# Layer 0: the first step of sums of a half behind tile 4, next to a step of values, instead of behind tile 2

## The edit

`SUM_STEPS` names the tiles behind which the two sum steps of a half stand. The first of the two goes from `w == 1` to `w == 3`, where a value step already stands; the second stays at `w == 7`, where a value step stands as well.

```diff
-SUM_STEPS, EVAC_STEPS, DEVAC = (1, 7), (9, 8, 8, 8), (0, 11)
+SUM_STEPS, EVAC_STEPS, DEVAC = (3, 7), (9, 8, 8, 8), (0, 11)
```

## What the kernel has to compute

```python
xn = _layernorm(x)
qs = (xn @ Wq.T).reshape(b, s, H, 2, F)          # H = 8, F = 16
ks_ = (xn @ Wk.T).reshape(b, s, H, 2, F)
vs = (xn @ Wv.T).reshape(b, s, H, DH)            # DH = 32
scores = jnp.einsum('bqhif,bkhif->ibhqk', qs, ks_) * scale
atts = jax.nn.softmax(scores, axis=-1)           # exp(score - max) / sum over the keys
att = atts[0] - diff_weight * atts[1]
o = jnp.einsum('bhqk,bkhe->bqhe', att, vs)
...
```

## Where the time went without the edit

| | |
|---|---|
| median of three runs | 1203.26 us |
| the profiled execution: span | 1204.5 us |
| TensorE matmul busy (PE) | 1161.7 us, 96% |
| VectorE busy (DVE) | 901.2 us, 75% |
| ScalarE busy (ACT) | 677.8 us, 56% |
| GpSimd busy (POOL) | 571.2 us, 47% |
| sum steps (`d_bank`, line 808) | 496 matmuls, 68.7 to 590.8 us |
| the same line, busy | 66.2 us |

### One profiled run, no edit

The page is one execution under the profiler, slowest core; times in us unless marked ns, Lnnn a source line. Parts: engine busy times, 40 slices in busy tenths (PEclk is TensorE's granted clock), DMA queues, the critical chain, the costliest instruction groups (busy, mean ns, idle before and its releaser), DMA issues. The chain is left out here.

```text
span 1204.5 us, 34940 instructions
## 1 busy us (share of the span) xinstructions
PE 1161.7 (96%) x14327; PEld 755.9 (63%) x14327; DVE 901.2 (75%) x1993; ACT 677.8 (56%) x1302; POOL 571.2 (47%) x599
## 2 busy tenths in 40 slices
PE   6999999999999999999989999999999999999997
PEld 5433444444444444443368787878879787887976
DVE  6777887868788887878275967778687767768766
ACT  4357676776777677666643544445344444535453
POOL 2156686776868586777622413232231413223131
PEclk8589999999999999999989999999999999999999
DMA  8445254553525345352240010010101001010100
GB/s 236 105 96 135 70 138 119 116 151 79 143 71 136 104 115 132 93 156 72 71 127 1 4 54 3 12 46 4 54 4 54 4 16 41 4 54 4 36 4 19
DMA packets 57998, 86.80 MB, mean 72 GB/s; under 512 B 8304, under 2 KB 38256, under 8 KB 57840
## 3 DMA queue, kind: packets, MB, share of 16 engines
q1 hardware_dynamic: 57680, 84.31, 26.6%
q10 hardware_dynamic: 160, 0.26, 0.1%
HBM read 50.40 MB, written 33.55 MB: 70 GB/s over the span
## 5 line engine op out<-in xcount | busy, mean ns | idle before, releaser
L1111 DVE TENSOR_REDUCE negmax<-s_bank 128x1 f32<-128x512 f32 x512 | 330.2, 679 | 74.3 <-PE s_bank L759 73.7
L1306 POOL TENSOR_TENSOR room<-room 128x512 f32<-128x512 f32 x248 | 310.9, 1286 | 121.7 <-ACT room L925 121.7
L925 ACT ACTIVATE room<-t_bank 128x512 f32<-128x512 f32 x512 | 284.1, 600 | 84.2 <-PE t_bank L769 80.6
L769 PE MATMUL t_bank<-qst,kst 50*128 50x512 f32 x512 | 202.6, 472 | 6.1 <-ACT room L925 5.7
L759 PE MATMUL s_bank<-kst,qst 48*128 48x512 f32 x512 | 195.6, 475 | 5.1 <-DVE negmax L1111 2.9
L769 PEld LDWEIGHTS t_bank<-qst,kst 50*128 50x128 f32 x512 | 82.1, 189 | 102.1 <-ACT room L925 62.2
L2068 POOL TENSOR_TENSOR win<-rt,apart 128x512 f32<-128x512 f32 x32 | 41.9, 1331 | 211.6 <-DVE rt L1874 211.6
L1598 PE MATMUL pr<-xt_h,win_h 128*128 128x512 f32 x256 | 105.9, 414 | 0.0
L2055 POOL TENSOR_TENSOR ex<-ex,rc 128x256 f32<-128x256 f32 x64 | 41.7, 652 | 130.1 <-DVE rc L1902 130.1
L1598 PE MATMUL pr<-xt_l,win_h 128*128 128x512 f32 x256 | 100.5, 393 | 0.0
L1598 PE MATMUL pr<-xt_h,win_l 128*128 128x512 f32 x256 | 100.5, 393 | 0.0
(11 more groups left out here) (333 smaller groups left out, 2576.2 us busy)
## 6 DMA issues: line engine op xcount, KB each, us to landing
park<-qk_h SPq DMA_DIRECT2D x126, 128.0 KB, 2.4
qst<-park SPq DMA_DIRECT2D x64, 192.0 KB, 3.2
kst<-park SPq DMA_DIRECT2D x64, 192.0 KB, 4.2
park<-qk_l SPq DMA_DIRECT2D x64, 128.0 KB, 2.4
room<-in_x SPq DMA_DIRECT2D x8, 512.0 KB, 5.3
xr<-in_x SPq DMA_DIRECT2D x8, 512.0 KB, 6.0
room<-x SPq DMA_DIRECT2D x8, 512.0 KB, 4.0
out<-so SPq DMA_DIRECT2D x32, 128.0 KB, 1.7
```

The costliest lines, as they stand in the source:

```text
L769: pe.matmul(t_bank[w % 2][:, :], kst[slot][rows, j, c * P:(c + 1) * P], qst[slot][rows, j, :], start=True, stop=True).then_inc(m.t_done, 1)
L925: act.activation(probs[:, c, j, :], t_bank[w % 2][:, :], ACT.Exp, scale=SCALE0).then_inc(m.exp_done, 1)
L1111: dve.tensor_reduce(negmax[:, i_par, 2 * odd + j, c:c + 1], s_bank[n % S_BANKS][:, :], X, ALU.max, negate=True).then_inc(m.max_done, 1)
L1306: add = pool.tensor_tensor(sums[:, pair, h, :], probs[:, 2 * pair, h, :], probs[:, 2 * pair + 1, h, :], ALU.add)
```

## On the chip

| | before | after |
|---|---|---|
| median, 6 runs each | 1203.83 us | 1214.85 us |
| lowest to highest | 1199.99 to 1206.49 us | 1213.47 to 1218.88 us |
| profiled execution: span | 1204.5 us | 1214.2 us |

A forecast was written before the change was run, and what follows sets the result against it. The prediction took TensorE, working in order, to bound layer 0. Per batch 0.68 + 0.35 + 0.68 - 0.15 = 1.56 us lost, 11 us over seven full batches, gave 1214 us (range 1205 to 1220).

The forecast's parts named there:

- Step alone and side by side: TensorE in layer 0: a sum step alone takes 1.00 us, with a value step 1.85 against 2.00; 0.15 us saved per move.
- What the old place was worth: Sum step behind tile 2: leaving gains 0.17, 0.5, 0.17 us in halves one to three, against 0.85 paid behind tile 4.
- a job starts 0.06 us after its bank is empty: Side job behind tile 2, first half: bank empty at 466.92 us, start at about 466.98 without the sum step.
- Nothing gives the loss back: After tile 4: following jobs wait for banks filled later, so they shift too; a batch loses 1.56 us.
- The sum over seven full batches: Layer 0: 1.56 us lost per batch makes 11 us over seven full batches; the first batch adds little.
- the term of the last batch: Last batch of layer 0: counted among the seven full batches, each losing 1.56 us.
- the lost time vanishes in later waits: Later in each half: waits absorb the loss, closer steps save 0.15 us everywhere, giving 1198.6 us; no separate chance given.

## Looking back

### Why the prediction was right, and where its terms missed

The prediction was 1214 us (1205 to 1220); 1214.85 us was measured.

- **Main cause of the 11.0 us.** In layer 0 TensorE takes its work in order, and the sum step behind tile 2 stood in a gap in which the next side job waited for VectorE to empty the one bank that side jobs share. Moved away, it left the gap empty: TensorE now waits 0.75, 0.40 and 0.74 us there in the first, second and third half of a batch, and pays for the step again behind tile 4. With the step left out altogether a batch became only 1.91 us shorter, though its four steps take 1.00 us each; with the change and a third half's wait made shorter, that half went from 0.67 us over its old time to 0.07 us under it, while the same edit with the step in the old place changed the half by only 0.01.
- **Step alone and side by side: right.** Two steps that stand side by side were put at 1.85 us against 2.00 apart. The fourth half, where no wait was filled, got shorter by 0.13 us in the second to the seventh batch, also when the step was moved in that half alone.
- **What the old place was worth: right.** Gains of 0.17, 0.5, 0.17 and, for the fourth half, a whole step were forecast against a price of 0.85; measured were 0.18, 0.52, 0.18 and 1.00 against 0.85. The third half was not read from rows but put like the first, and came out like it. That a job starts 0.06 us after its bank is empty was put in without a row; it came out as 0.05 us in the first half and 0.06 in the second.
- **"Nothing gives the loss back": right inside a batch.** From tile 5 on the distance to the kernel before stays the same to 0.02 us up to the end of each half: +0.67 at tile 5 of the first half, +0.66 at tile 16. A batch lost 1.54 us; 1.56 were forecast.
- **The sum over seven full batches: the term of the last batch was mis-sized.** It was counted like the others, 1.56 us; in the profiled executions it took 2.6 us more. Behind tile 2 of its third and fourth half stands no side job, and there the sum step had filled another wait, that of the third tile for ScalarE: TensorE now waits 0.50 and 0.44 us. These halves lost 0.85 and about 0.6 us, where a loss of 0.68 and a gain of 0.15 were forecast; with the step moved in the fourth halves alone, the last of them got 0.62 us longer.
- **How near the forecast came is in part luck.** Layer 1, counted as unchanged, took 1.9 us less in the profiled execution after, which stays open, and makes up for more than the excess of the last batch. The profiled executions differ by 9.8 us and the medians by 11.0. The 9.2 us of the six batches between are explained term by term.
- **Rivals.** That a later sum step costs by itself fell: with a value step put in the old place and the sum step in the new one the time was 1203.64 us, the ratio 0.9998 (0.998 to 1.0016). That two steps side by side hold up ScalarE and VectorE fell with the fourth half, -0.13 us. That the lost time vanishes in later waits, which was the forecast's own other side (1198.6 us), fell with the distance that stays the same from tile 5 on.
- **What didn't separate them.** With the change and the side jobs put one tile later, to fill the gap with a tile, the kernel took 1220.05 us, 5.2 us more than with the change alone: the tile had a wait of its own, 0.51 us for ScalarE to empty one of the two banks of scores.

The Trainium skill, "Perfetto Trace Analysis", section "Optimizing Tensor Performance", says that independent matmul groups should rotate through different banks, so that one group's evacuation overlaps the next group's matmuls. The traces fit it: all side jobs share one bank, and in the first half its evacuation left TensorE waiting 0.75 us once no step into another bank stood between two jobs.

### What to carry to other kernels

Before you move a step of an in-order engine, look at what it covers: compare its end with the moment at which the instruction behind it could have started anyway. A step that fills a wait is worth only what sticks out of it (here 0.18 of 1.00 us), and in a new place it costs its full time less what it saves by its neighbour. The wait need not be the same everywhere: in the last batch, without the side job, the same step covered a score tile's wait for ScalarE. Not every instruction can fill a gap: it must not have a wait of its own there. A score tile put into this gap waited 0.51 us itself, for ScalarE.

### What the runs showed of the hardware

VectorE's subtraction of one 128x512 tile from another took 0.69 us in the kernels before and after, where one input lay in a PSUM bank (the memory that TensorE writes to). For a test both inputs were read from SBUF, while GpSimd added tiles of the same size out of SBUF, which takes 1.28 us for one addition (the median). The start of a first half and of a third half in that test, with the change:

```profile
470.21 1.28 POOL L1308 TENSOR_TENSOR room<-room 128x512 f32<-128x512 f32 x1
470.26 1.79 DVE L1137 TENSOR_TENSOR zt_l<-zt_h 128x512 fp32r<-128x512 f32 x1 [1.12 <-ACT zt_h L975]
...
471.45 1.72 POOL L1308 TENSOR_TENSOR room<-room 128x512 f32<-128x512 f32 x1
```

```profile
434.55 0.69 DVE L1133 TENSOR_TENSOR ot_l_loop<-ot_h 128x512 fp32r<-128x512 f32 x1 [0.38 <-ACT ot_h L964]
...
434.62 1.77 POOL L1308 TENSOR_TENSOR room<-room 128x512 f32<-128x512 f32 x1
```

In the first half the addition had started first and kept its 1.28 us; the subtraction took 1.79 us, and the next addition, started during the subtraction, 1.72. In the third half the subtraction had started first and kept its 0.69 us, and the addition took 1.77. The Trainium skill, "SBUF — State Buffer", section "Who interferes with whom", says that a VectorE instruction with two SBUF inputs contends with a GpSimd instruction that reads SBUF, and that the order of issue decides which of them is held up. These durations agree: whichever had started first kept its time, and the other lost 0.4 to 1.1 us.
